# Second pipeline step of a fused two-layer block: GpSimd's weight splits, one query product and four unread products placed elsewhere

### What does this kernel compute?

```python
# x, ctx: 8 sequences of 128 rows, 512 wide, f32
x = x + tanh(g_xattn[0]) * autocorrelation(layernorm(x), ctx, ctx)
#   FFT correlation of query and key along the sequence, per channel; the 9 best delays,
#   a softmax over them, the values delayed (clamped at the last row) and summed
x = x + tanh(g_ffn[0]) * sparse_ffn(layernorm(x))
#   inter = x @ c1.T @ c2.T; in each of 56 blocks of 32 the first largest picks one hidden unit:
#   h = relu(x . w1[idx]); out = h @ w2t[idx]        (1792 hidden units in all)
x = x + tanh(g_xattn[1]) * latent_attention(layernorm(x), ctx)      # 16 heads, 32 latents
x = x + tanh(g_ffn[1]) * permuted_per_head_ffn(layernorm(x))        # gelu
```

### What was edited?

GpSimd's splits 10, 11 and 12 wait for the second mask of tile 0, split 13 for the third, and 14 to 16 for the fourth; before, 10 and 11 waited for tile 1's negated maxima and 12 to 16 for the third mask. In step 1 ScalarE copies the first context coefficients ahead of the feed-forward's transposed copies, and TensorE does the query product between the gate's first product and its second, rather than behind the first chunk's hidden product. In step 1 TensorE also does four products that nobody reads, between the last chunk's hidden product and the mixing matmuls.

```diff
@@ gpsimd, step @@
                         split(7, 8)
                         pool.wait_ge(*b_sel.upto(0, 1))
                         split(9)
-                        pool.wait_ge(*a_nmx.upto(1))
-                        split(10, 11)
+                        pool.wait_ge(*b_sel.upto(0, 2))
+                        split(10, 11, 12)
                         pool.wait_ge(*b_sel.upto(0, 3))
-                        split(*range(12, NPIECES))
+                        split(13)
+                        pool.wait_ge(*b_sel.upto(0, 4))
+                        split(*range(14, NPIECES))
@@ scalar @@
-            def context_copies(s):
+            def context_copies(s, js=(0, 1)):
                 act.wait_ge(*a_xo.upto(s - 1))
-                for j in range(2):
+                for j in js:
...
             def step(t, par, a, b, c):
                 sa, sb_, sc = t, t - 1, t - 2
+                if t == 1:
+                    context_copies(sa, (0,))
                 if b:
                     ffn_T(sb_)
...
                 if a:
-                    context_copies(sa)
+                    context_copies(sa, (1,) if t == 1 else (0, 1))
@@ tensor, step @@
                 if b:
                     gate_1(sb_)
+                if t == 1:
+                    query_coefficients(sa)
                 if c:
                     attention_T(sc)
...
                     hidden(0, sb_)
                     gate_2(1, sb_)
-                if a:
+                if a and t != 1:
                     query_coefficients(sa)
...
                     hidden(3, sb_)
                 if c:
                     attended_T(sc)
+                if t == 1:
+                    keep_up(4, desc)
                 if a:
                     mixed(sa)
```

### What does the profiler show before the change?

How to read it: one execution, slowest core, us unless ns; L and a number is a source line. 1 busy time by engine, 2 the same in 40 slices (tenths; PEclk the granted TensorE clock), 3 DMA queues, 4 the chain that set the end, 5 groups by cost and what they waited for, 6 DMA issues and landing times.

```text
span 427.2 us, 7334 instructions
## 1 busy us (share of the span) xinstructions
PE 391.7 (92%) x2643; PEld 280.5 (66%) x2643; DVE 325.7 (76%) x728; ACT 211.6 (50%) x589; POOL 75.0 (18%) x99
## 2 busy tenths in 40 slices
PE   7887969999999999999999999999999899989872
PEld 3335745687768776876787678767886687656441
DVE  2857894899789977998799879987998686644511
ACT  5727510646173717381648164816571437486431
POOL 1276464100110011001100110012000310100243
PEclk9999998999999999999999999999999999989998
DMA  8866300020012001110111010101000580001251
GB/s 292 292 197 195 120 0 26 1 76 2 0 51 74 2 0 51 35 40 2 50 33 42 2 51 9 68 0 51 0 28 12 153 329 2 27 24 39 86 173 49
DMA packets 19108, 28.65 MB, mean 67 GB/s; under 512 B 1665, under 2 KB 10881, under 8 KB 19073
## 3 DMA queue, kind: packets, MB, share of 16 engines
q1 hardware_dynamic: 9552, 17.50, 12.5%
q0 software_dynamic: 1552, 6.42, 4.4%
q10 hardware_dynamic: 7968, 4.26, 3.5%
HBM read 22.02 MB, written 6.29 MB: 66 GB/s over the span
## 4 chain that ended last, share of the span: by engine, by line
PE 46%; DVE 32%; ACT 12%; issue 8%; POOL 1%; ACTq 0%; DVEq 0%; POOLq 0%
PE bank L830 9%; PE bank L714 7%; PE bank L777 6%; PE bank L810 6%; DVE ffn L1205 3%; PE bank L772 3%; ACT probs_all L588 2%; PE bank L736 2%; DVE eq L1190 2%; DVE kmax L1195 2%; DVE work L1121 2%; DVE eq L1197 2%; PE bank L932 2%; DVE bmax L1188 2%; DVE work L1133 2%
## 5 line engine op out<-in xcount | busy, mean ns | idle before, releaser
L588 ACT ACTIVATE probs_all<-bank,nsmax 128x128 f32<-128x128 f32 x128 | 45.3, 386 | 27.6 <-DVE nsmax L1226 27.6
L425 POOL TENSOR_TENSOR vare<-mv,eps 128x1 f32<-128x1 f32 x32 | 7.3, 228 | 289.7 <-DVE mv L1110 289.7
L551 ACT ACTIVATE hT_hi<-bank 128x512 fp32r<-128x512 f32 (+1 forms) x32 | 17.4, 545 | 76.5 <-PE bank L714 76.5
L830 PE MATMUL bank<-w_hi,hT_hi 128*128 128x512 f32 x112 | 35.6, 433 | 0.8 <-ACT hT_hi L551 0.6
L810 PE MATMUL bank<-w_hi,x1T_hi 128*128 128x512 f32 (+1 forms) x128 | 34.6, 392 | 0.3 <-DVE x1T_lo L1258 0.3
L777 PE MATMUL bank<-work,inv 128*128 128x512 f32 x64 | 30.7, 625 | 2.4 <-DVE work L1159 2.4
L830 PE MATMUL bank<-w_hi,hT_lo 128*128 128x512 f32 x112 | 31.4, 396 | 0.0
L810 PE MATMUL bank<-w_hi,x1T_lo 128*128 128x512 f32 (+1 forms) x128 | 31.3, 366 | 0.0
L830 PE MATMUL bank<-w_lo,hT_hi 128*128 128x512 f32 x112 | 31.3, 395 | 0.0
L810 PE MATMUL bank<-w_lo,x1T_hi 128*128 128x512 f32 (+1 forms) x128 | 31.3, 366 | 0.0
L588 ACT ACTIVATION_READ_ACCUMULATOR probs_all<-bank,nsmax 128x1 f32 x128 | 28.9, 225 | 0.0
(11 more groups left out here) (155 smaller groups left out, 869.9 us busy)
## 6 DMA issues: line engine op xcount, KB each, us to landing
probs_all<-in_w SPq DMA_DIRECT2D x8, 512.0 KB, 3.9
scratch<-probs_all ACTq DMA_DIRECT2D x14, 256.0 KB, 2.3
ctx_in<-in_ctx SPq DMA_DIRECT2D x8, 256.0 KB, 3.2
x_and_x<-in_x SPq DMA_DIRECT2D x8, 256.0 KB, 3.5
q_and_va<-in_ctx_t SPq DMA_DIRECT2D x8, 256.0 KB, 2.7
x_and_x2n<-in_w SPq DMA_DIRECT2D x3, 512.0 KB, 5.7
q_and_va<-in_w SPq DMA_DIRECT2D x3, 512.0 KB, 3.7
probs_all<-in_c2r SPq DMA_DIRECT2D x2, 448.0 KB, 7.1
```

The source lines that it names most:

```text
L551: act.activation(hT_hi[:, 0:n], bank[4][:, 0:n], ACT.Copy).then_inc(b_hT.sem, 1)
L588: e = act.activation(pr[:, k % 2, r, :], score_bank(k, s)[:, r * P:(r + 1) * P], ACT.Exp, bias=nsmax[:, r, k:k + 1], accum_out=sums[:, r, ...
L830: m = pe.matmul(bank[7][:], x[:, k * P:(k + 1) * P], w[:, k0 // P + k, :], start=q == 0 and j == 0, stop=q == nq - 1 and j == len(passes) - 1)
```

### How long did it take before?

| | |
|---|---|
| median of 3 | 428.77 us (428.57 to 429.84) |
| the profiled execution, its own time | 429.06 us |
| its span in the trace | 427.2 us |
| mean granted clock of TensorE | 0.987 |
| busy: TensorE, VectorE, ScalarE, GpSimd | 391.7 us (92%), 325.7 us (76%), 211.6 us (50%), 75.0 us (18%) |
| the chain that ended last | TensorE 46%, VectorE 32%, ScalarE 12%, issue 8% |

### Did it help?

The edit saved 0.61% of the run time.

The changed kernel takes 426.50 us (median of 6, 425.56 to 427.09), against 429.30 us for the kernel before (6 runs, 428.31 to 430.17): a ratio of 0.9939, 95% interval 0.9920 to 0.9958, or by this ratio 2.6 us less (1.8 to 3.4).

A forecast was written before the change was run, and what follows sets the result against it. The prediction took TensorE's waits for VectorE in the second step as the bound: mixing matmuls starting 1.1 us earlier and taking 2.0 us less make 3.1 us, so 425.7 us, range 424.5 to 427.8 us.

The forecast's parts named there:

- GpSimd's split held VectorE at the fourth mask: Second step, fourth mask's last comparison: held by GpSimd on SBUF; 2.10 us should become 0.42, mix products about 1.7 us earlier.
- The wait ahead of the mixing matmuls cost twice: as a wait and as a slow clock: Before the mixing matmuls: TensorE idle 1.91 us, then 5.40 us at partly 0.50 clock; full clock should save 2.0 us.
- The matmuls would start 1.1 us earlier: Second step's mixing matmuls: TensorE ready at 62.6 after four products, when the first mix products arrive; start 1.1 us earlier.
- slow case: Clock still falls, products delay the mixing, early splits hold VectorE's weight step: 429.5 us; slower by over 0.3% given 0.04.
- The four products would lie in what is left of the wait: TensorE ahead of the mixing matmuls: four unread products, about 0.24 us each, 1.0 us in all, inside the remaining wait.
- The key product would still be held by the piece that comes at 57.3 us: Fourth mask's key product on VectorE: the piece replacing the thirteenth at 57.3 still holds it up; no further gain there.
- The query product gives up to 0.3 us: Second step: the query product leaves VectorE's 0.30 us wait, giving up to 0.3 us.
- Later steps keep the gain: After the second step: work runs from engine to engine, no transfer on the path, so the 3.1 us should stay.
- The way to the other side: Strongest slower outcome: clock falls anyway, products delay mixing, weight step held, 0.7 us more; 429.5 us; slower by over 0.3% 0.04.

### Why was the prediction right, and where its sum was off?

The forecast was 425.7 us, 3.1 us less than before; measured were 426.5 us and 2.6 us less (1.8 to 3.4). The main cause of the measured outcome is GpSimd's new order of splits. It frees VectorE's last comparison of the fourth mask (2.10 to 0.43 us), so TensorE no longer waits 1.91 us ahead of the mixing matmuls and these run at the full clock. With the new order alone the second step is 2.41 us shorter in the trace, as much as with the whole change, and the kernel took 1.8 us less than before (1.0 to 2.5).

- **GpSimd's split held VectorE at the fourth mask.** Right. The last comparison took 2.10 us while a split ran and 0.43 us without one. Every held step ends at the end of a split or up to 0.55 us behind it. The Trainium skill, SBUF — State Buffer, section "Who interferes with whom", says that GpSimd shares VectorE's second SBUF port pair, and that a VectorE instruction with two SBUF inputs (where the GpSimd instruction reads SBUF), or one in a two-port mode such as `tensor_scalar` can enter, is blocked for the whole GpSimd instruction when that one was issued first. The traces agree: all four held steps here are of these kinds (key 1.08 us, comparison 2.10, weight step 2.51, negated maxima 1.14), and those that read PSUM with one SBUF tensor ran at their usual length beside a split (0.42 us for the first comparison).
- **The wait ahead of the mixing matmuls cost twice: as a wait and as a slow clock.** Right. Before, TensorE was busy 0.29 us of the two from 62 to 64, then had 0.68 and 0.50 of its clock (the lower of its two levels, 1.2 GHz) and took 5.40 us for eight matmuls. The eight then took 1.97 us less by the chain that ended last (5.40 to 3.43) and 1.80 by the timeline (5.40 to 3.60, with a start inside the products' last 0.16 us), against a forecast of 2.0; close on 0.3 us of the 1.97 is that they follow other matmuls now, since behind a wait they took 3.70 at the full clock. With the four products in that wait and nothing else changed, these took 3.70 us, the step was 1.71 us shorter, and the kernel took 1.2 us less (0.4 to 1.9). With the query product alone, and the wait left at 1.91 us, they took 5.40 again.
- **The matmuls would start 1.1 us earlier.** This is the term that was mis-sized. They started 0.60 us earlier by the timeline (32.16 us behind the step's first normalise on VectorE against 32.76) and 0.44 by the chain (32.32); with what they took less, either way of counting gives the step's 2.4 us. The forecast had TensorE done with the last hidden product 0.2 us earlier and 1.0 us of products behind it; measured from the same normalise it was done 0.56 us later (31.43 us against 30.87), and the products took 0.88. The reason is that the first of the early splits was running when VectorE came to the negated maxima: 0.17 became 1.14 us, and all behind it, TensorE's work too, came 0.97 us later, against which the query product's 0.39 us stands. The forecast feared such a hold for the weight step alone, as part of its slow case, and gave it nothing in the sum. VectorE's own mix products came 1.08 us earlier by this account (0.38 from the query product, 1.67 from the comparison, less 0.97 at the maxima), and 1.11 in the trace; without the unread products the matmuls started 1.11 us earlier as well. With splits 10 to 12 placed as before and only the later ones behind the fourth mask, the maxima took 0.17 us and the matmuls did start 0.97 us earlier than in the changed kernel; but 0.90 us of it was given back at the end of the step, where GpSimd's backlog delayed the second stage's inverse root. So the hold at the maxima was real, and taking it away like this is worth 0.07 us by the step's end.
- **The four products would lie in what is left of the wait.** Wrong: without them 0.23 us of a wait was left. Without the products the step was 0.40 us shorter still, at the full clock.
- **The key product would still be held by the piece that comes at 57.3 us.** Right: 1.08 us before and after. The forecast named the pieces wrongly, though: it put the split that had run at 59.79 us (13, counted from 0) behind the mask. That split is the one that comes at 57.7 now, and 14 to 16 follow the mask. The comparison is free either way.
- **The query product gives up to 0.3 us.** It gave 0.39 us alone, by the step's length; the sum had counted 0.2.
- **Later steps keep the gain.** Right: 2.41 us at the step's end, 2.51 by the last tile's query matmuls at 375 us.
- **The way to the other side** was a clock that falls all the same and a held weight step (VectorE's cut of the softmax weights to the chosen delays). Neither came; the weight step ended up 2.51 us long only when the early splits were put behind the maxima, and the kernel then took 428.0 us, 0.5 us less than before (-0.5 to 1.5).

### What carries over to other kernels?

When GpSimd works on SBUF beside VectorE, list VectorE's steps with two SBUF inputs and its small `tensor_scalar` steps in every place where the GpSimd work may land, not only in the place that it leaves; a step of 0.17 us became one of 1.14. Work moved off one step has to be done somewhere: behind the mask it delayed a 0.2 us operation on GpSimd that the next stage waited for. And fill a wait with unread matmuls only while there is one: four of them were worth 1.7 us of the step with the long wait and cost 0.4 us once it was gone.

### What was not expected of the hardware?

The clock fell after a wait of only 1.91 us (with one of 1.47 us that began five microseconds ahead of it), and stayed at 1.00 after a wait of 1.03 us in the same place: 0.9 us of unread products parted the two, and the matmuls behind them took 3.70 us rather than 5.40.

The length of the wait alone does not settle it, though. With the early splits behind the negated maxima TensorE waited 1.31 us and then, 0.8 us of work later, 1.74 us; it was busy for 0.48 of the two microseconds from 58 to 60, and the granted clock stayed at 1.00:

```profile
56.98 0.36 PE L804 MATMUL bank<-c_s,r_s 128*128 128x256 f32 x1 [1.31 <-DVE eq L1198]
...
59.52 0.66 PE L718 MATMUL bank<-ident,ffn 128*128 128x128 f32 x4 [1.74 <-DVE ffn L1213]
```

What decides is open. Both traces with the 1.91 us wait show the fall in the second step and the six others do not, but only one execution of each kernel was traced. The kernel before took between 426.14 us (mean granted clock 0.996) and 430.26 us (0.988) in its timed executions, and whether the clock falls in the second step in all of them is not shown.

The other surprise is how late falls of the clock part the traces: the same 15.50 us stretch took 16.06 in one, and between 410 and 420 us the granted clock lay between 0.71 and 1.00 in traces of nearly equal kernels.

A hold does not strike every step that works on SBUF. VectorE's `match_replace` on 128x128 took 0.28 us beside a split, as long as in later steps, where GpSimd has no splits (0.27 to 0.28).
